# Register loads in two parts, later weights behind gathered rows, and warm products between the order's products

**Trace summary.** How to read it: one execution, slowest core, us unless ns; L and a number is a source line. 1 busy time by engine, 2 the same in 40 slices (tenths; PEclk the granted TensorE clock), 3 DMA queues, 4 the chain that set the end, 5 groups by cost and what they waited for, 6 DMA issues and landing times.

```text
span 71.9 us, 2060 instructions
## 1 busy us (share of the span) xinstructions
PE 60.9 (85%) x751; PEld 45.0 (63%) x751; DVE 38.4 (53%) x170; ACT 35.4 (49%) x95; POOL 27.8 (39%) x48
## 2 busy tenths in 40 slices
PE   4988799998987798998898589999999999998300
PEld 1334445325366442596665579999999999997200
DVE  4706989989999778964772124442522221111100
ACT  3682769995030599001231563546666666666000
POOL 6302850029607284066877800000000555555730
PEclk9999999999999999965999999999999999999999
DMA  0999999940040405507999999999997211111110
GB/s 1 265 304 312 302 290 290 308 172 0 5 146 9 146 0 147 145 0 163 307 287 324 363 388 380 381 382 389 381 343 285 84 43 39 37 43 37 39 37 0
DMA packets 13402, 13.61 MB, mean 189 GB/s; under 512 B 952, under 2 KB 9424, under 8 KB 13392
## 3 DMA queue, kind: packets, MB, share of 16 engines
q1 hardware_dynamic: 12608, 11.77, 52.5%
q0 software_dynamic: 640, 1.57, 7.1%
q10 hardware_dynamic: 144, 0.13, 0.7%
HBM read 8.49 MB, written 1.57 MB: 140 GB/s over the span
## 4 chain that ended last, share of the span: by engine, by line
PE 36%; DVE 22%; DMA 15%; POOL 11%; issue 7%; SPq 2%; ACT 1%; ACTq 0%; DVEq 0%; POOLq 0%
PE ps L973 15%; PE ps L949 15%; DMA acc<-x_rows,order 9%; DMA x_sb<-in_x_dram 6%; POOL acc L354 6%; DVE stats L488 2%; DVE x L560 2%; DVE vk L524 2%; DVE attn L542 2%; PE ps L902 2%; DVE qf L517 2%; DVE nearly L532 2%; DVE short L530 2%; PE ps L839 2%; PE ps L930 2%
## 5 line engine op out<-in xcount | busy, mean ns | idle before, releaser
L451 ACT ACTIVATE hid<-ps,pair_b 128x128 f32<-128x128 f32 x60 | 17.1, 368 | 14.6 <-PE ps L949 14.6
L360 POOL DMA_INDIRECT out_dram<-acc,order x8 | 7.8, 974 | 19.7 <-DVE acc L734 19.7
L973 PE MATMUL ps<-w_sb,hid 128*64 128x128 f32 x208 | 13.6, 272 | 0.0
L949 PE MATMUL ps<-pair_sxT,w_sb 128*64 128x128 f32 x208 | 13.6, 273 | 0.0
L734 DVE SCALAR_TENSOR_TENSOR acc<-ps,share,acc 128x128 f32 (+1 forms) x15 | 5.3, 351 | 12.7 <-PE ps L973 12.4
L949 PEld LDWEIGHTS ps<-pair_sxT,w_sb 128*64 128x64 f32 x208 | 11.8, 137 | 0.0
L973 PEld LDWEIGHTS ps<-w_sb,hid 128*64 128x64 f32 x208 | 11.2, 137 | 0.0
L766 PE MATMUL ps<-ones 128*128 128x512 bf16 x32 | 9.5, 429 | 1.0 <-DVE ones L457 1.0
L354 POOL DMA_INDIRECT acc<-x_rows,order x8 | 8.0, 1003 | 5.5 <-DVE order L676 3.4
L766 PEld LDWEIGHTS ps<-ones 128*128 128x128 bf16 x32 | 3.0, 106 | 4.7 <-issue 2.2
L716 DVE COPY sxT<-ps 128x128 f32<-128x128 f32 x7 | 2.0, 291 | 6.9 <-PE ps L930 6.2
(11 more groups left out here) (152 smaller groups left out, 101.7 us busy)
## 6 DMA issues: line engine op xcount, KB each, us to landing
w_sb<-in_w_dram SPq DMA_DIRECT2D x15, 256.0 KB, 5.6
w_sb<-w_all SPq DMA_DIRECT2D x13, 256.0 KB, 7.0
w_all<-in_w_dram SPq DMA_DIRECT2D x4, 512.0 KB, 7.5
c_sb<-in_ctx_dram SPq DMA_DIRECT2D x2, 256.0 KB, 3.8
x_sb<-in_x_dram SPq DMA_DIRECT2D x2, 256.0 KB, 4.3
x_rows<-x SPq DMA_DIRECT2D x2, 256.0 KB, 2.3
x_rows<-xn SPq DMA_DIRECT2D x2, 256.0 KB, 2.3
vcr_sb<-in_vcr_params_dram SPq DMA_DIRECT2D x1, 212.5 KB, 4.8
```

The lines of the kernel that those rows point to most:

```text
L360: pool.indirect_dma_start(out=out_rows, out_offset=bass.IndirectOffsetOnAxis(ap=order[:, b:b + 1].bitcast(U32), axis=0), in_=acc[:, b, 0:D ...
L451: last = act.activation(hid[:, i % HIDS, c, :], ps[i % HRING][:, c * P:(c + 1) * P], ACT.Gelu, bias=pair_b1[:, i, c:c + 1])
L949: mm = pe.matmul(ps[i % HRING][j * HALF:(j + 1) * HALF, c * P:(c + 1) * P], w1_sb[:, i, c * P + j * HALF:c * P + (j + 1) * HALF], rows, st ...
L973: mm = pe.matmul(to[j * HALF:(j + 1) * HALF, 0:D], hid[:, i % HIDS, c, j * HALF:(j + 1) * HALF], weights[:, c, :], start=False, stop=(c == ...
```

**Timings so far.**

- median of three runs: 74.31 us
- profiled execution: 73.7 us
- its span: 71.9 us
- TensorE busy: 60.9 us (85%)
- VectorE busy: 38.4 us (53%)
- ScalarE busy: 35.4 us (49%)
- GpSimd busy: 27.8 us (39%)
- mean granted TensorE clock: 0.976

**Reference program.**

```python
# x, ctx: (8, 128, 128); 16 heads of depth 8
q = elu(layernorm(x) @ wq + bq) + 1
k = elu(ctx @ wk + bk) + 1
v = ctx @ wv + bv
attn = q * (k / cumsum_over_heads(k)) * v
x = x + tanh(g_xattn) * (attn @ wc + bc)

t = layernorm(x).reshape(1024, 128)
probs = softmax(t @ Wr)                       # 8 experts
e = argmax(probs); p = max(probs)
out = p * (gelu(t @ W1[e] + b1[e]) @ W2[e] + b2[e])      # W1[e]: 128x512, W2[e]: 512x128
x = x + tanh(g_ffn) * out
```

**Patch.** SyncE reads the numbers of pairs 1 to 3 in one load of registers and issues their weights, then reads the other ten. Pair 3's weights no longer wait for block 1's rows; those of pair 4 wait for block 2's rows and those of pair 5 for block 3's. Six warm products ahead of the order's products become seven, and a product of 256 columns, with an output that nothing reads, follows each of the first seven of the order's eight products.

```diff
+    EARLY = 4
...
-        def values_of(engine, table, limit):
+        def values_of(engine, table, first, end, limit):
             _, values = nc.values_load_multi_w_load_instructions(
-                table[0:1, 1:LAST], engines=[engine], min_val=0, max_val=limit,
+                table[0:1, first:end], engines=[engine], min_val=0, max_val=limit,
...
-            for i, e in enumerate(values_of(mybir.EngineType.SP, pair_expert, E - 1), 1):
-
-                if i == 3:
-                    sp.wait_ge(rows_in[1], 16)
-                if i >= AHEAD:
-                    sp.wait_ge(h_ps, i - AHEAD + 1)
+            def load_weights(i, e):
                 sp.dma_start(w1_sb[:, i, :], w1[bass.ds(e, 1), :, :].rearrange("o d f -> d (o f)")).then_inc(w1_in[i % WRING], 16)
                 sp.dma_start(w2_sb[:, i, :, :], w2_all[:, bass.ds(e, 1), :, :].rearrange("p o c d -> p (o c) d"))\
                     .then_inc(w2_in[i % WRING], 16)
+
+            for i, e in enumerate(values_of(mybir.EngineType.SP, pair_expert, 1, EARLY, E - 1), 1):
+                load_weights(i, e)
+            for i, e in enumerate(values_of(mybir.EngineType.SP, pair_expert, EARLY, LAST, E - 1), EARLY):
+
+                if i < AHEAD:
+                    sp.wait_ge(rows_in[i - 2], 16)
+                else:
+                    sp.wait_ge(h_ps, i - AHEAD + 1)
+                load_weights(i, e)
...
-            blocks = [0, *values_of(mybir.EngineType.DVE, pair_block, NT - 1), NT - 1]
+            blocks = [0, *values_of(mybir.EngineType.DVE, pair_block, 1, LAST, NT - 1), NT - 1]
...
-            keep_warm(6, 3)
+            keep_warm(7, 3)
             pe.wait_ge(b1T_done, 1)
 
             pe.wait_ge(token_in_done, 1)
             for t in range(NT):
                 pe.wait_ge(in_column_done, t + 1)
                 mm = pe.matmul(ps[7][:, 0:NT], in_column[:, t, :], token_in[:, t, :], start=(t == 0), stop=(t == NT - 1))
+                if t < NT - 1:
+                    pe.matmul(ps[3][:, 0:2 * P].rearrange("p (t s) -> p t s", s=P), ones[:],
+                              ones[:].unsqueeze(1).broadcast_to([P, 2, P]), start=True, stop=True)
             mm.then_inc(order_ps, 1)
```

**Predicted.** TensorE was taken as bound by rows gathered by token, block 4's transpose setting the end. Vanished waits (1.35 us) and sooner first hidden values (0.25 us) gave 74.31 - 1.35 - 0.25 = 72.7 us, range 71.9 to 74.1.

**Effect.** The edit cost 2.5% of the run time.

The kernel became slower: 76.34 us, the median of four runs (75.65 to 76.85), against 74.41 us (73.57 to 74.65, four runs); ratio 1.025, 95% interval 1.013 to 1.037, so the loss is clear of the noise, but whether it is over 2% is not settled. Forecast were 72.7 us, with a range of 71.9 to 74.1. The profiled execution took 75.65 us with a span of 73.8 us, 1.9 us longer than before. Some executions on the chip were disturbed; the ratios leave them out, and where a run has no ratio its undisturbed times are named.

The account below looks back on a forecast made before the run.

Parts of the forecast that it names:

- gate parts ready at 35.48 us as before: Gate products behind TensorE's first-row products: they wait for VectorE's gate parts, ready at 35.48, so little of faster products counts.
- no new wait for rows: TensorE before blocks 3 and 4: waits of 1.12 and 0.23 us both go, 1.35 us, as rows 2 to 4 land in a gap.
- strongest way to the slower side: DMA engines: pair 3's weights, 0.5 MB at some 370 GB/s, put block 4 back by 1.4 us, giving 75.7 us.
- Pairs 4 and 5, expected to start about when they did: Later weights: pairs 4 and 5 start about when they do in the kernel before, which is early enough.
- a later fall of TensorE's clock: TensorE before the gates: the clock may fall over the pause left by faster first-row products, taking back part of the gain.
- SyncE's first issue: SyncE's first weight issue: near 29.8 instead of 31.82, with three register loads first; pairs 1 to 3 about 2 us earlier.
- The order was not delayed: Order products on TensorE: the warm products fit between them, so the order comes at most 0.1 us later.
- almost none of that counted: First-row products on TensorE: 3.31 us shortened by up to 1.4 us, of which only 0.25 us is taken as gain.

**Why the prediction was wrong.**

**The main cause.** The early weights lengthened a load of registers that the change does not touch. VectorE reads thirteen block numbers between building the selection for the first rows and computing the gate parts, from which TensorE makes the gate products. Before, this load took 3.18 us and ended at 33.3; the DMA engines moved nothing from 30 to 32 and 125 GB/s from 32 to 34. With the weights issued at 29.95 instead of 31.82 they moved 114, 244 and, from 34 to 36, 370 GB/s, and the load took 5.28 us, so the gate parts started 2.12 us later, the gate products at 37.66 instead of 35.53, and the span grew by 1.9 us. With SyncE's single load of thirteen numbers and its old waits put back, and the warm products kept, the load took 3.18 us and the undisturbed runs 73.80 and 74.38 us, within those of the kernel before (73.42 to 74.50). With SyncE's part kept and the warm products undone, the load took 4.64 us and the undisturbed runs 75.32 and 75.82 us. With constants in place of VectorE's load, so that the pairs work on other rows, and all else as in the change, the ratio to the kernel before was 1.000 (0.992 to 1.008) instead of 1.025.

**Why the load grew.** Two large transfers in place of the early weights gave 5.47 us; six issues at register addresses with 64 bytes in place of each 2 KB gave 3.18 us. So the bytes in flight do it, as far as one trace of each shows. SyncE's second load of registers, which ran beside VectorE's from 33.6 in the change, is not the cause: with the two large transfers it began at 40.8, after VectorE's load had ended, and that load was long all the same. Through which path the bytes act was not tried.

**The step that failed first: gate parts ready at 35.48 us as before.** They were ready at 37.60. The prediction took VectorE's time up to the gates as fixed. Its idle time of 1.5 us in the kernel before was the tail of the load of registers, and that load is longer beside the early weights. This one term, put at nothing in the sum, is 2.1 us.

**The step that failed second: no new wait for rows.** A pair is a block of 128 gathered rows with one expert, whose weights are loaded for it. The prediction let TensorE's two waits for gathered rows, 1.12 us before block 3 and 0.23 us before block 4, vanish, since SyncE's ten later loads would leave a gap in the weights. They did vanish, and the gap served those rows: block 4's landed 3.5 us after their issue at 36.57, near 40.1, against 42.8 before. But block 2's rows landed later, 6.2 us after their issue at 32.81, near 39.0, where TensorE had them at 37.93 before. In the change this stays hidden, because the late gates keep TensorE longer: block 2's transpose, which needs them, starts at 40.96.

With constants in place of VectorE's load TensorE waited 1.04 us for block 1's rows and 1.76 us for block 2's. With pair 3's weights, in addition, held behind block 1's rows as in the kernel before, block 2's transpose came 1.28 us earlier, counted from VectorE's copy of the order of the rows, the wait of 1.17 us for block 1's rows stayed, and the undisturbed runs took 72.14 and 72.33 us, against 73.54 to 74.52 for the kernel before on that chip. The prediction had named pair 3's weights as its strongest way to the slower side, 1.4 us and 75.7 us in all. The mechanism exists, but in the change itself it stayed hidden and the loss came from elsewhere, so that 75.7 lies near the 76.34 measured is luck. Pairs 4 and 5, expected to start about when they did, had their weights issued at 39.14 and 40.32 instead of 36.49 and 37.79, as pair 4's now wait for block 2's rows; no product waited for them.

**The clock, a caveat that came true by another pause.** The prediction feared a later fall of TensorE's clock over the pause that faster first-row products leave. That pause alone did nothing: with SyncE's single load and its old waits put back and the warm products kept it was 1.54 us, and the clock stayed at 2.4 GHz. In the change TensorE waited 3.53 us for the late gate parts. The granted clock was then half, 1.2 GHz, from about 38.5 to 41.9, and the sixteen products of the first result lasted 1.92 us instead of 1.04. The Trainium skill ("TensorE: Matmul & The Clock Gate", Part 1) says that the clock follows the engine's own activity; these two runs agree. So the late gates cost twice: their own 2.1 us, and slow products behind them, which by my estimate took about what the vanished waits for rows gave back: from gate products to block 4's transpose took 7.3 us before and 7.2 us after.

**What was right.** SyncE's first issue was expected near 29.8 and came at 29.95. The order was not delayed: its copy came 0.14 us later, and the expert numbers ahead of it were already 0.13 us later. The products of the first rows took 1.97 us instead of 3.31, and, as expected, almost none of that counted. That this was owed to the added warm products is not shown: with them left out and SyncE's part kept, the same products also took 1.97 us in the profiled execution.

**What to carry to other kernels.**

An engine's stretch without busy time can be a load of registers; ask the trace for it before taking it as fixed, and ask which transfers an earlier issue will put beside it. When transfers are moved forward, look for every small wait for memory in that window, on all engines, and for smaller transfers that wanted to go first. And do not add up waits on one engine as a gain until the next limit behind them is timed: here the gates and block 2's rows both stood close behind.

**What the runs showed of the hardware.**

- A load of registers on VectorE, thirteen numbers, took 3.18 us in three traces with little traffic beside it (3.182, 3.180 and 3.181 us; at most 125 GB/s in any window of 2 us) and 4.64, 5.28 and 5.47 us in three with some 1.5 MB of transfers beside it (320 to 406 GB/s from 34 to 36).
- SyncE's load of three numbers took 1.33 us and that of thirteen 3.33 us: 2.00 us for ten more, 0.20 us each. The Trainium skill ("Runtime: NRT & Kernel Launch", Instruction fetch mechanics) gives some 200 ns per register for loads from HBM; here, from a tile on the chip, these two durations agree with it. SyncE's loads of ten do not: they took from 1.16 to 2.89 us, so 0.20 us each is no rule here. One of them took 2.33 us in the change, while the window from 34 to 36 moved 370 GB/s, and 1.47 us with the warm products undone, where that window moved 320; with constant blocks it took 1.16 us at 271. So bytes in flight alone do not set the duration on every engine. Why is open.
- The clock's first fall is not fixed by the products alone: with the warm products undone, TensorE's instructions up to there are those of the kernel before, and the clock stayed at full from 30 to 36, where the kernel before had it at half from 32 to 34. Why is open.
- The granted clock fell to half about the end of TensorE's pauses of 2.89, 3.53 and 4.04 us before the gate products or within 1 us of it, and stayed at full over those of 1.54 and 1.55 us.
